# A state-space scan with gated feed-forward passes: the first unit's opening rebuilt, and later loads moved

## The chip, the cores and the metric

One core of a Trainium2 chip runs the whole program. The metric is the device time of one execution in microseconds (us); the time before is 367.1 us, the median of three runs. The engines are PE (matmul), ACT (activations), DVE and POOL (elementwise work), and SP, which here only issues copies. Each engine works through its own instructions in order; semaphores tie them together.

## The reference

Two layers run one after the other over `x` of 4 batches x 256 positions x 256 features. Each has a state-space mixer, driven by a second input `ctx` (4 x 256 x 128), and then a feed-forward part. For one batch the mixer computes, with 256 inner channels and 16 states:

```
xc    = conv1d(in_proj_w @ ctx, conv_w)      # 4 taps, each channel by itself, causal
u     = silu(xc + conv_b)
x_dbl = x_proj_w @ u                         # 8 rows for dt, 16 rows B, 16 rows C
delta = softplus(dt_proj_w @ x_dbl[:8] + dt_proj_b)
state = state * exp(delta * A) + (delta * u) * B      # a recurrence over the 256 positions
y     = (sum over states of state * C + D * u) * silu(layernorm(x))
```

`y` is added to `x`. The feed-forward part of layer 0 is a gated one with 1024 hidden features (`w_gate`, `w_up`, `w_down`); that of layer 1 has 8 experts of 176 hidden features, of which each token uses its best two (`w1`, `w3`, `w2`). All of it is in float32.

## The kernel before, in words

**Units and passes.** The mixer's projections are made per unit, a layer with one or two batches: `UNITS` has five, of which units 0 and 1 are one batch of layer 0 each and unit 2 is two batches of layer 1. The recurrence and the feed-forward part go by pass, a layer with one batch (`ORDER`, nine passes, the last two of them half as long). A pass has eight blocks `k`: two halves `h` of the channels, each in four groups `g` of 32 channels. A block has 4 x 256 columns (4 states a column group) on 128 partitions. For each block ACT makes the decays into PSUM (`decay`, L847, four activations, in two parts), POOL the products with B (`times_b`, L1184), DVE the scan (L993), and DVE or POOL the product with C (L1000 or L1197, as `C_ON_POOL` says); PE sums over the states (`sum_half`, L645) after every four blocks.

**The path from ctx to the first block.** `conv` (L613) does projection and convolution at once: DVE multiplies the taps into the projection (`scale_taps`, L1123), and each tap is one matmul on a shifted `ctxt`, four for each half. `conv_silu` (L766) makes `u`; for units in `BY_TANH` it is a tanh and a copy on ACT (L774, L777) and a product on DVE (`conv_u`, L1008). `project_x` (L624) and `keep_x` (L784) give B, C and the dt rows, `project_dt` (L634) the argument of softplus, which is computed as max(s, 0) + log(1 + exp(-|s|)) with a correction of rounding: `dt_abs`, `dt_exp`, `dt_ln`, `dt_more` on ACT (L792 to L823), and `val_chain` (L490) with the stages lost, log, delta, delta_u on DVE for unit 0 and on POOL for the others. Its last write, a memset (L522), lets SP copy `val` into `spread` (`fill`, L563), 16 copies for a pass, in which each channel is repeated over partitions. The rows of B and C go to DRAM (`store_bc`, L542) and come back repeated into `bcrep` (`load_rep`, L552).

**Queues.** SP issues all copies in one order: taps, parameters, dt projection, the first half of `x`, `ctx`, the rest of the taps and projections, the second half of `x`; then for each pass its rows and its `spread`; behind pass 0's the weights `wg`, `wu`, `wd`, behind pass 1's `w1`, `w3`, `w2`. Two loads are issued by ACT (L934, L935), none by POOL.

**The order of the work.** The table `SLOT` gives each step a slot, and every engine walks the slots upwards and issues its own steps. Scan `k` stands at slot `8k`, its decays eight slots earlier. The opening has negative slots. The PSUM banks follow from the same table (`bank_uses`, L276). Gate groups (`GATES`) normalise `x` and take SiLU (`gate_stats` on DVE, `gate_power` on POOL, `gate_silu` on ACT, L872, between two loads of an activation table). PE first clears the two sums with matmuls on zeros (L732).

Of the kernel before, what the change touches and what calls it, by code (L numbers as in the profile page):

```python
# [5 lines left out]
P = 128  # L6
# [9 lines left out]
TICK = 4  # L16
# [20 lines left out]
GATES = ((0, 1), (4, 5), (2,), (3,), (6,), (FIRST,))  # L37


def moe(p):  # L40
    return ORDER[p][0] == 1
# [51 lines left out]
def first_group(p):  # L93
# [3 lines left out]
HIDDEN_ON_POOL = ((0, 0, 1, 1),  # L97
# [7 lines left out]
                  (0, 0, 1, 1))  # L105
# [15 lines left out]
def silu_on_act(p):  # L121
# [12 lines left out]
BY_TANH = {2, 3, 4}  # L134
SLOT = {
    "make_a": (-134,),
    "constants": (-49,),
    "conv": (-135, -120, -114, -110, -69, -2, 32, 48, 59, 67),
    "conv_silu": (-137, -125, -65, -46, -22, -13, 39, 50, 54, 62),
    "conv_u": (-22, 9, 45, 52, 64, 68),  # L140
    "project_x": (-116, -29, 68, 184, 288),
    "keep_x": (-116, -7, 63, 185, 308),
    "project_dt": (-115, 20, 68, 210, 297),
    "dt_abs": (-116, -4, 69, 188, 313),
    "dt_exp": (-116, 8, 73, 193, 313),
    "dt_more": (19, 19, 77, 204, 314),
    "dt_ln": (-111, 30, 92, 216, 335),
    "lost": (-108, -49, 88, 206, 327),
    "log": (-96, -22, 90, 212, 338),
    "delta": (-89, -16, 91, 222, 352),  # L150
    "delta_u": (-88, -14, 91, 224, 357),
    "times_b": (-87, -79, -74, -64, -62, -54, -52, -11, -7, 4, 34, 74, 74, 84, 88, 92, 124, 128, 131, 139, 150, 151,
# [3 lines left out]
    "c_pool": (-53, -43, -43, -43, -43, -8, -8, 25, 25, 25, 25, 25, 25, 25, 117, 117, 144, 144, 155, 155, 155, 168,  # L156
# [1140 lines left out]
```

## Time and profile before

| | |
|---|---|
| median of 3 runs | 367.1 us (366.01 to 370.63) |
| the profiled execution | 371.45 us, span 368.6 us |
| PE busy | 322.0 us (87%), 1700 instructions |
| DVE busy | 287.1 us (78%), 402 |
| ACT busy | 262.2 us (71%), 561 |
| POOL busy | 273.8 us (74%), 212 |
| copies | 37.42 MB, mean 102 GB/s |

The busy share is a mean over stages with different limits. The stages are seen in the busy time by stretch, and the opening in the timeline of each engine. Times in the rows are from the span's start. The rows that the prediction uses stand in a section of their own.

### The profile page before, as it was taken

The numbers are of one execution on the slowest core, as the hardware profiler recorded it, in microseconds if no ns is written. First come the engines' busy times: TensorE is split into PE (matmuls) and PEld (weight loads), VectorE is DVE, ScalarE is ACT, GpSimd is POOL, SyncE is SP. The second block draws the span as 40 slices with busy tenths as digits, with TensorE's granted clock in tenths as the row PEclk, the third lists the DMA queues.
The fourth block names the chain that finished last, engine by engine and source line by source line (L and its number), as shares of the span: only waits on it lengthen the run. The fifth ranks groups of instructions, "written<-read, shape, count | busy, mean of one in ns | idle before, by whom it ended". The sixth has DMA issues, their size and how long they took to land.

```text
span 368.6 us, 5571 instructions
## 1 busy us (share of the span) xinstructions
PE 322.0 (87%) x1700; PEld 217.1 (59%) x1700; DVE 287.1 (78%) x402; ACT 262.2 (71%) x561; POOL 273.8 (74%) x212
## 2 busy tenths in 40 slices
PE   3877498649988989599889999999999999999996
PEld 2642143237666647345664667778877756776765
DVE  1170998899989979869998789989999779966130
ACT  2499998877756989868765889854687786743271
POOL 0117999999999999789974999999999467331211
PEclk9989599858999999889989999999999999999999
DMA  7369756963874530018332530078230114000000
GB/s 227 115 159 227 307 110 152 318 259 98 193 145 108 121 106 17 1 33 196 87 86 57 122 102 15 2 167 153 54 76 11 29 30 115 2 15 17 0 14 14
DMA packets 33437, 37.42 MB, mean 102 GB/s; under 512 B 3288, under 2 KB 31896, under 8 KB 32640
## 3 DMA queue, kind: packets, MB, share of 16 engines
q1 hardware_dynamic: 33120, 36.81, 38.7%
q10 hardware_dynamic: 288, 0.26, 0.3%
q8 instruction: 13, 0.21, 0.3%
q14 instruction: 16, 0.13, 0.1%
HBM read 18.97 MB, written 1.31 MB: 55 GB/s over the span
## 4 chain that ended last, share of the span: by engine, by line
PE 23%; POOL 19%; issue 8%; DVE 4%; ACT 4%; POOLq 0%; ACTq 0%; DVEq 0%
POOL ring L1184 9%; PE gen L696 8%; PE gen L727 4%; POOL ring L1197 4%; PE hp L696 3%; POOL hid L1204 3%; PE yps L645 2%; PE gen L716 2%; DVE ring L993 1%; ACT upc L921 1%; ACT hp L847 1%; POOL rstd L1213 1%; POOL val L508 1%; POOL val L503 1%; POOL val L518 1%
## 5 line engine op out<-in xcount | busy, mean ns | idle before, releaser
L1184 POOL TENSOR_TENSOR ring<-spread,bcrep 128x1024 f32<-128x1024 f32 (+2 forms) x72 | 151.4, 2118 | 4.5 <-DMA spread<-val 3.7
L847 ACT ACTIVATE hp<-spread,par 128x256 f32<-128x256 f32 (+2 forms) x288 | 115.5, 443 | 25.0 <-DVE ring L1000 16.3
L993 DVE TENSOR_TENSOR_SCAN hp<-hp,ring 128x1024 f32<-128x1024 f32 (+2 forms) x53 | 104.3, 1968 | 3.5 <-POOL ring L1184 2.0
L696 PE MATMUL gen<-w,xnt 128*128 128x352 f32 x216 | 74.1, 484 | 6.5 <-ACT upc L921 4.1
L1204 POOL TENSOR_TENSOR hid<-th,upc 128x352 f32<-128x352 f32 (+1 forms) x25 | 26.2, 1052 | 47.5 <-ACT upc L921 27.8
L696 PEld LDWEIGHTS gen<-w,xnt 128*128 128x128 f32 x216 | 39.7, 195 | 32.1 <-ACT upc L921 6.2
L1000 DVE TENSOR_TENSOR ring<-hp,bcrep 128x1024 f32<-128x1024 f32 (+1 forms) x53 | 56.0, 1057 | 0.8
L993 DVE TENSOR_TENSOR_SCAN ring<-hp,ring 128x1024 f32<-128x1024 f32 x19 | 43.3, 2282 | 3.9 <-ACT hp L847 3.9
L1197 POOL TENSOR_TENSOR ring<-ring,bcrep 128x1024 f32<-128x1024 f32 x19 | 44.7, 2356 | 0.0
L613 PE MATMUL gen<-ctxt,hid 128*128 128x512 f32 (+1 forms) x64 | 31.7, 658 | 12.9 <-DVE hid L1123 7.7
L727 PE MATMUL gen<-w,hid 128*128 128x256 f32 x176 | 39.9, 381 | 0.1
L645 PE MATMUL yps<-ring,par 128*32 128x256 f32 (+1 forms) x576 | 34.4, 382 | 2.4 <-POOL ring L1197 1.7
L727 PEld LDWEIGHTS gen<-w,hid 128*128 128x128 f32 x176 | 32.7, 190 | 6.3 <-ACT hid L931 1.0
L691 PE MATMUL gen<-xnt,wg 128*128 128x256 f32 x128 | 31.8, 400 | 1.8 <-ACT xnt L891 1.8
L691 PE MATMUL gen<-xnt,wu 128*128 128x256 f32 x128 | 31.1, 392 | 1.1 <-DVE th L1057 1.1
L613 PEld LDWEIGHTS gen<-ctxt,hid 128*128 128x128 f32 x64 | 15.1, 243 | 28.2 <-issue 27.1
L716 PE MATMUL gen<-wd,hid 128*128 128x256 f32 x128 | 28.9, 381 | 1.6 <-POOL hid L1204 0.8
L645 PEld LDWEIGHTS yps<-ring,par 128*32 128x32 f32 x576 | 18.5, 116 | 18.8 <-issue 13.5
L1057 DVE SCALAR_TENSOR_TENSOR th<-th,gen 128x352 f32<-128x352 f32 (+1 forms) x41 | 23.5, 577 | 7.2 <-ACT th L906 6.8
L691 PEld LDWEIGHTS gen<-xnt,wg 128*128 128x128 f32 x128 | 24.8, 199 | 7.1 <-ACT xnt L891 2.7
L691 PEld LDWEIGHTS gen<-xnt,wu 128*128 128x128 f32 x128 | 24.6, 196 | 7.3 <-issue 2.4
L906 ACT ACTIVATE th<-gen 128x352 f32<-128x352 f32 (+1 forms) x41 | 20.6, 507 | 11.3 <-PE gen L696 7.9
(118 smaller groups left out, 399.3 us busy)
## 6 DMA issues: line engine op xcount, KB each, us to landing
spread<-val SPq DMA_DIRECT2D x112, 128.0 KB, 2.3
bcrep<-bc_rows SPq DMA_DIRECT2D x32, 256.0 KB, 6.5
w<-w_t SPq DMA_DIRECT2D x3, 1408.0 KB, 8.7
spread<-val SPq DMA_DIRECT2D x32, 64.0 KB, 2.0
xs<-x SPq DMA_DIRECT2D x2, 512.0 KB, 7.5
wg<-w_gate_t SPq DMA_DIRECT2D x1, 1024.0 KB, 5.1
wu<-w_up_t SPq DMA_DIRECT2D x1, 1024.0 KB, 6.9
wd<-w_down_t SPq DMA_DIRECT2D x1, 1024.0 KB, 9.0
```

The costliest lines, as they stand in the source:

```text
L613: last = nc.tensor.matmul(ps[:, 0:L * nb], wconv[:, lay * HV + h, k, :], ctxt[:, b0:b0 + nb, k:k + L], start=(k == 0), stop=(k == DC - 1))
L645: last = nc.tensor.matmul(yps[GC * g:GC * (g + 1), h, 0:k], sely, states(ring[:, (NG * n + g) % NR], p, k)[:, m, :], start=False, stop=(m ...
L691: last = nc.tensor.matmul(ps[:, a * L:(a + 1) * L], w[:, k, (2 * j + a) * P:(2 * j + a + 1) * P], tokens(p)[:, k, :], start=(k == 0), stop ...
L696: last = nc.tensor.matmul(ps[:, 0:EC], tokens(p)[:, k, i * P:(i + 1) * P], w[:, k, EC * c:EC * (c + 1)], start=(k == 0), stop=(k == KX - 1))
L716: last = nc.tensor.matmul(ps[:, t * DX:(t + 1) * DX], hid[:, p % 2, k, t * P:(t + 1) * P], wd[:, k, :], start=(k == 0), stop=(k == HID // ...
L727: last = nc.tensor.matmul(ps[:, 0:DX], hidt[t][:, k, :], w2[:, k, :], start=(k == 0), stop=(k == NK - 1))
L847: ins = nc.scalar.activation(states(hp[k % 2][:], p, n)[:, m, :], spread[:, g, 0, h, 0:n], ACT.Exp, scale=aneg[:, a:a + 1])
L993: nc.vector.tensor_tensor_scan(by_b if c_on_pool(k) else tile, tile, by_b, 0.0, ALU.mult, ALU.add)\
L1000: nc.vector.tensor_tensor(states(ring[:, k % NR], p, step_of(p)), states(hp[k % 2][:], p, n)[:, :, n - step_of(p):n], rows_bc(p, 1), ALU.m ...
L1184: ins = nc.gpsimd.tensor_tensor(to, spread[:, g, 1, h, 0:n].unsqueeze(1).to_broadcast([P, NM, n]), rows_bc(p, 0), ALU.mult)
L1197: nc.gpsimd.tensor_tensor(tile, tile, rows_bc(p, 1), ALU.mult)\
L1204: nc.gpsimd.tensor_tensor(hidden_cols(p, j), buffer(th, first_group(p) + j, p), buffer(upc, pool_groups(p, j) - 1, p), ALU.mult).then_inc( ...
```

## The change

- **First unit's convolution.** Unit 0 is projected by one matmul for each half, with no taps in it; DVE applies the four taps in four steps (`conv_taps`) in `th`, and ACT takes SiLU from there.
- **Softplus of unit 0 by half.** The steps of `dt_abs`, `dt_exp`, `dt_ln` and of `val_chain` are made for one half of the channels at a time (`first_abs` to `first_delta`), under the table `natural_log_exp_and_others`; `spread` of pass 0 is filled by half, 32 copies of 64 KB.
- **Copies.** POOL issues eight copies that bring the rows of B and C for pass 0 (`load_first_rep`). `wg` stands behind the fills of pass 0, `wu` behind the rows of pass 1, `wd` and the second half of `x` behind the fills of pass 1. The opening loads have a new order; the parameters are split in two, and SP waits for the projection before it loads `x`.
- **PE's opening.** Eight matmuls on ones (`keep_warm`) before the first convolution, and eight more behind it with the two that open the sums.
- **Work that changes engine.** DVE makes the first product (`first_product`) and the value chain of unit 1, both POOL's before. Unit 1 takes the tanh form. One group of pass 0 and the two of pass 8 leave POOL for DVE; one product with C of pass 6 does too.
- **Order.** The gate group of passes 4 and 5 moves from second to fourth, and all slots are new.

```diff
-GATES = ((0, 1), (4, 5), (2,), (3,), (6,), (FIRST,))
+GATES = ((0, 1), (2,), (3,), (4, 5), (6,), (FIRST,))
...
-HIDDEN_ON_POOL = ((0, 0, 1, 1),
+HIDDEN_ON_POOL = ((0, 0, 1, 0),
...
-             (1, 0, 0, 0, 1, 1, 1, 0),
-             (0, 0, 1, 0, 0, 0, 0, 1),
-             (1, 0, 0, 1, 0, 1, 0, 0))
-BY_TANH = {2, 3, 4}
+             (1, 0, 0, 0, 1, 0, 1, 0),
+             (1, 0, 1, 0, 0, 0, 1, 1),
+             (1, 1, 0, 1, 1, 1, 0, 0))
+BY_TANH = {1, 2, 3, 4}
...
+            sync.dma_start(inp[:, 0:HV], in_proj_t[:, 0:HV]).then_inc(in_proj, 16)
+            sync.dma_start(par[:, 0:NPAR0], params[:, 0:NPAR0]).then_inc(in_par, 16)
+            sync.dma_start(dtp[:], dt_proj_t).then_inc(in_dtp, 16)
+            sync.wait_ge(in_proj, 16)
+            sync.dma_start(xs[:, 0:2 * TT], x[:, 0:2 * TT]).then_inc(in_x[0], 16)
+            sync.dma_start(par[:, NPAR0:], params[:, NPAR0:]).then_inc(in_par1, 16)
             for h in range(HV):
                 sync.dma_start(taps[:, h], conv_w[0:1, h].to_broadcast([P, DC, P])).then_inc(in_taps[h], 16)
...
+            def first_fill(h, g):
+                sync.wait_ge(first_du, 2 * (h + 1))
+                for i in range(NM):
+                    sync.dma_start(spread[GC * i:GC * (i + 1), g, :, h, :], val[GC * g:GC * (g + 1), :, h, 0:L])\
+                        .then_inc((spread_in, spread_half)[h][g], 16)
+
+            store_bc(0)
+            for g in range(NG):
+                first_fill(0, g)
+            store_bc(1)
+            for g in range(NG):
+                first_fill(1, g)
+            sync.dma_start(wg[:], w_gate_t).then_inc(in_ffn[0], 16)
+            load_rep(1)
...
+            def keep_warm(n):
+                pe.wait_ge(first_ones, 1)
+                for _ in range(n):
+                    nc.tensor.matmul(yps[:, 0, :], ones[:, 0:P], ones[:], start=True, stop=True)
+
+            def open_sums():
+                for h in range(HV):
+                    last = nc.tensor.matmul(yps[:, h, :], ones[:, 0:P], ones[:], start=(h == 0), stop=(h == HV - 1),
+                                            skip_group_check=True)
+                last.then_inc(y_opened, 1)
...
+                if i == 0:
+                    pe.wait_ge(in_ctx0, 16)
+                    pe.wait_ge(in_proj, 16)
+                    ps = claim(("conv", i, h))
+                    done(nc.tensor.matmul(ps[:, 0:L], inp[:, h, :], ctxt[:, 0, DC - 1:], start=True, stop=True),
+                         ("conv", i, h))
...
-            pe.wait_ge(zeros_set, 1)
-            for h in range(HV):
-                last = nc.tensor.matmul(yps[:, h, :], zeros[:, 0:P], zeros[:], start=(h == 0), stop=(h == HV - 1),
-                                        skip_group_check=True)
-            last.then_inc(y_opened, 1)
+            keep_warm(8)
...
+            keep_warm(8)
             for slot in SLOTS:
...
-            act.dma_start(inp[:, 0:HV], in_proj_t[:, 0:HV]).then_inc(in_proj, 16)
-            act.wait_ge(in_par, 16)
-            nc.scalar.activation(aneg, aneg, ACT.Exp).then_inc(a_exp, 1)
...
+                            nc.scalar.preload_act_table_set("natural_log_exp_and_others")
...
+            def conv_taps(h):
+                ps = full(dve, ("conv", 0, h))
+                dve.wait_ge(in_par, 16)
+                t = th[:, h, 0, :]
+                nc.vector.tensor_scalar(t, ps[:, 0:L], cw0[:, h, DC - 1:DC], None, ALU.mult).then_inc(taps_step, 1)
+                for d in range(1, DC):
+                    dve.wait_ge(taps_step, (DC - 1) * h + d)
+                    ins = nc.vector.scalar_tensor_tensor(out=t[:, d:], in0=ps[:, 0:L - d], scalar=cw0[:, h, DC - 1 - d:DC - d],
+                                                         in1=t[:, d:], op0=ALU.mult, op1=ALU.add)
+                    if d < DC - 1:
+                        ins.then_inc(taps_step, 1)
+                free(ins, ("conv", 0, h))
+
+            def make_pos(h):
+                dve.wait_ge(first_abs, h + 1)
+                ps = full(dve, ("project_dt", 0, h))
+                free(nc.vector.tensor_scalar(pos[:, h, 0:L], ps[:, 0:L], chan[:, 0, h, 1:2], 0.0, ALU.add, ALU.max),
+                     ("project_dt", 0, h))
+
+            def make_lost(h):
+                dve.wait_ge(first_exp, h + 1)
+                more, e = val[:, 1, h, 0:L], mag[:, h, 0:L]
+                nc.vector.tensor_scalar(more, e, 1.0, -1.0, ALU.add, ALU.add).then_inc(first_lost_step, 1)
+                dve.wait_ge(first_lost_step, 2 * h + 1)
+                nc.vector.tensor_tensor(more, e, more, ALU.subtract).then_inc(first_lost_step, 1)
+                dve.wait_ge(first_lost_step, 2 * h + 2)
+                wait_read(dve, ("project_dt", 0, h))
+                nc.vector.tensor_tensor(pos[:, h, 0:L], more, pos[:, h, 0:L], ALU.add).then_inc(first_lost, 1)
+
+            def make_delta(h):
+                dve.wait_ge(first_ln, h + 1)
+                dve.wait_ge(first_lost, h + 1)
+                delta = val[:, 0, h, 0:L]
+                nc.vector.tensor_tensor(delta, delta, pos[:, h, 0:L], ALU.add).then_inc(first_delta, 1)
+                dve.wait_ge(first_delta, h + 1)
+                nc.vector.tensor_tensor(val[:, 1, h, 0:L], delta, u[:, 0, h, 0:L], ALU.mult).then_inc(first_du, 1)
+                dve.wait_ge(first_du, 2 * h + 1)
+                nc.vector.memset(delta[:, 0:1], BIG).then_inc(first_du, 1)
+
+            def first_product():
+                dve.wait_ge(spread_in[0], 16 * NM)
+                dve.wait_ge(first_rep[0], 16 * NM)
+                nc.vector.tensor_tensor(ring[:, 0], spread[:, 0, 1, 0, :].unsqueeze(1).to_broadcast([P, NM, L]),
+                                        rows_bc(0, 0), ALU.mult).then_inc(first_times_b, 1)
...
+            def load_first_rep(q):
+                pool.wait_ge(bc_stored, 16)
+                for i in range(NM):
+                    src = bc_rows[0, :, 0:L].rearrange("(q m i) l -> i q m l", q=2, i=NM)[i:i + 1, q]
+                    pool.dma_start(bcrep[GC * i:GC * (i + 1), 0, q], src.to_broadcast([GC, NM, L]))\
+                        .then_inc(first_rep[q], 16)
```

## Rows read from the trace of the kernel before

**Rows 1.** Busy time by stretch: us, then PE, PEld, DVE, ACT, POOL, granted clock, DMA share.
```profile
30.00:150.00 120.00, 97.69 (x490) 61.01 (x488) 105.94 (x104) 98.71 (x195) 118.17 (x73) 0.90 0.60 162
...
200.00:366.00 166.00, 161.69 (x929) 118.14 (x927) 126.71 (x205) 111.43 (x261) 113.14 (x97) 1.00 0.22 51
```
**Rows 2.** Timeline of ACT, 0 to 50 us: start, us, instruction, count, idle before.
```profile
15.01 1.28 ACT L947 ACT_TABLE_LOAD   x1
...
16.30 0.38 ACT L784 ACTIVATE xdbl<-gen 40x256 f32<-40x256 f32 x1
...
17.46 0.91 ACT L792 ACTIVATE mag<-hp,par 128x256 f32<-128x256 f32 x2 [0.78 <-PE hp L634]
...
22.29 2.08 ACT L872 ACTIVATE sz<-xs,shift,rstd 128x256 f32<-128x256 f32 x4
...
31.87 0.69 ACT L774 ACTIVATE th<-gen,chanh 128x512 f32<-128x512 f32 x1
...
32.59 0.63 ACT L777 ACTIVATE th<-th 128x512 f32<-128x512 f32 x1
...
35.17 0.86 ACT L847 ACTIVATE hp<-spread,par 128x256 f32<-128x256 f32 x2
```
**Rows 3.** Timeline of DVE, 0 to 62 us.
```profile
19.40 0.87 DVE L500 TENSOR_SCALAR pos<-hp,par 128x256 f32<-128x256 f32 x2
...
22.46 0.69 DVE L518 TENSOR_TENSOR val<-val,u 128x512 f32<-128x512 f32 x1
...
23.22 0.06 DVE L522 MEMSET val<- 128x2 f32 x1
...
37.12 2.29 DVE L993 TENSOR_TENSOR_SCAN ring<-hp,ring 128x1024 f32<-128x1024 f32 x1 [3.12 <-ACT hp L847]
...
60.06 2.28 DVE L993 TENSOR_TENSOR_SCAN ring<-hp,ring 128x1024 f32<-128x1024 f32 x1
```
**Rows 4.** Timeline of PE, 0 to 62 us.
```profile
1.10 2.07 PE L732 MATMUL yps<-zeros 128*128 128x256 f32 x4 [1.10 <-POOL zeros L1221]
...
8.23 6.25 PE L613 MATMUL gen<-ctxt,hid 128*128 128x256 f32 x16 [5.06 <-DVE hid L1123]
...
16.73 1.12 PE L634 MATMUL hp<-xdbl,dtp 8*128 8x256 f32 x4 [0.61 <-ACT xdbl L784]
...
17.79 3.72 PE L613 MATMUL hp<-ctxt,hid 128*128 128x256 f32 x16
...
54.14 7.14 PE L613 MATMUL gen<-ctxt,hid 128*128 128x512 f32 x16
```
**Rows 5.** Timeline of POOL, 30 to 91 us.
```profile
30.07 13.89 POOL L1184 TENSOR_TENSOR ring<-spread,bcrep 128x1024 f32<-128x1024 f32 x6 [2.17 <-DMA spread<-val]
...
48.53 1.28 POOL L503 TENSOR_TENSOR val<-mag,val 128x512 f32<-128x512 f32 x1
...
65.51 2.35 POOL L1197 TENSOR_TENSOR ring<-ring,bcrep 128x1024 f32<-128x1024 f32 x1
...
90.52 0.10 POOL L522 MEMSET val<- 128x4 f32 x1
```
**Rows 6.** Timeline of SP, 16 to 35 us.
```profile
16.70 0.33 SPq L542 DMA_DIRECT2D bc_rows<-xdbl  x1
...
18.22 1.81 SPq L552 DMA_DIRECT2D bcrep<-bc_rows  x4
...
23.31 10.75 SPq L563 DMA_DIRECT2D spread<-val  x16
```
**Rows 7.** Timelines of ACT and DVE, 155 to 161 us.
```profile
155.73 1.28 ACT L872 ACT_TABLE_LOAD   x1
...
160.88 0.42 DVE L1017 TENSOR_TENSOR sz<-yps,sz 128x256 f32<-128x256 f32 x1 [2.86 <-PE yps L645]
```
**Rows 8.** Timeline of PE, the last transposes.
```profile
359.39 0.66 PE L707 MATMUL hp<-par,hid 128*128 128x128 f32 x4 [0.32 <-POOL hid L1204]
...
360.55 0.55 PE L707 MATMUL hp<-par,hid 128*128 128x128 f32 x3 [0.50 <-POOL hid L1204]
```

More of the change, by code:

```diff
@@ new lines @@
+    "conv_taps": (-153, -152),
+    "a_exp": (-136,),
+    "make_a": (-135,),
+    "conv": (-146, -142, -93, -57, -29, -26, 14, 22, 39, 41),
+    "conv_silu": (-152, -152, -103, -87, -26, -10, 22, 37, 47, 59),
+    "conv_u": (-105, -95, -24, -23, 38, 43, 60, 67),
+    "project_x": (-129, -57, 13, 180, 274),
+    "keep_x": (-150, -58, -4, 180, 287),
+    "project_dt": (-112, -24, 44, 184, 296),
+    "first_abs": (-130, -111),
+    "dt_abs": (-9, 69, 189, 313),
+    "first_exp": (-122, -109),
+    "dt_exp": (20, 70, 194, 314),
@@ L216, in indices @@
         return [(0,)]
+    if kind == "scale_taps":
+        return [(0,), (1,)]
+    if kind == "conv_taps":
+        return [(0, h) for h in range(HV)]
+    if kind.startswith("first_"):
+        return [(h,) for h in range(2)]
     if kind in ("conv", "conv_silu", "conv_u"):
         return [(i, h) for i in units for h in range(HV) if kind != "conv_u" or i in BY_TANH]
-    if kind in ("project_x", "keep_x", "project_dt", "dt_abs", "dt_exp", "dt_more", "dt_ln", "lost", "log", "delta", "delta_u"):
+    if kind in ("project_x", "keep_x", "project_dt"):
@@ L220, in indices @@
         return [(i,) for i in units]
+    if kind in ("dt_abs", "dt_exp", "dt_more", "dt_ln", "lost", "log", "delta", "delta_u"):
+        return [(i,) for i in units[1:]]
     if kind in ("gate_stats", "gate_aggr", "gate_power", "gate_silu"):
@@ L260 @@
 SLOTS = range(min(AT), max(AT) + 1)
-READER = {"conv": "conv_silu", "project_x": "keep_x", "project_dt": "dt_more", "turn_y": "add_y", "turn_x": "keep_xt",
+READER = {"conv": "conv_u", "project_x": "keep_x", "turn_y": "add_y", "turn_x": "keep_xt",
           "route": "top2", "gate": "silu", "up": "hidden", "turn_h": "keep_h", "down": "add_down"}
 def reader_of(kind, p, *at):
-    if kind == "conv" and p in BY_TANH:
-        return "conv_u", p, *at
+    if kind == "conv" and p == 0:
+        return "conv_taps", p, *at
+    if kind == "project_dt":
+        return ("dt_more", p) if p else ("first_pos", *at)
     if kind == "gate" and silu_on_act(p):
@@ L284, in bank_uses @@
         for kind, p, *at in AT.get(slot, []):
-            if kind not in READER or (kind == "down" and not moe(p) and at[0]):
+            if (kind not in READER and kind != "project_dt") or (kind == "down" and not moe(p) and at[0]):
                 continue
@@ L387, in build @@
             "lost_ready", "log_ready", "delta_ready", "du_ready"))
+        first_ones, taps_step, u_made = sem("first_ones"), sem("taps_step"), sem("u_made")
+        first_abs, first_exp, first_ln, first_pos = (sem(f"first_{n}") for n in ("abs", "exp", "ln", "pos"))
+        first_lost, first_delta, first_du, first_times_b = (sem(f"first_{n}") for n in ("lost", "delta", "du", "times_b"))
+        first_lost_step = sem("first_lost_step")
+        spread_half = [sem(f"spread_half{g}") for g in range(NG)]
+        first_rep = [sem(f"first_rep_{n}") for n in ("b", "c")]
         bc_stored = sem("bc_stored")
@@ L424, in block_of, with spread_of @@
             return (p, *divmod(r, NG))
+        def spread_of(p, h, g):
+            return (spread_half[g], 16 * NM) if p == 0 and h else (spread_in[g], 16 * NM * (p + 1))
         def group_use(n):
@@ L955, in _ @@
                         dt_ln(p)
-                    elif kind == "dt_more" and p > 0:
+                    elif kind == "dt_more":
                         dt_more(p)
```

297 lines of the change are left out of this document (163 added, 134 removed), and 12 rows, old and new, of the table SLOT.

## The prediction

> **What bounds the kernel now.** I read the busy time by stretch first. From 30 to 150 us POOL works 118.17 of 120 us and DVE 105.94; from 200 to 366 PE works 161.69 of 166 us at a granted clock of 1.00 [rows 1]. So two stages matter: up to about 150 the recurrence runs as fast as POOL makes products, with DVE close behind; after 200 PE works off what it was given, so the end comes earlier only by as much as PE gets its work earlier. Ahead of both lies an opening in which POOL and DVE have nothing. The timelines of that opening come next: the chain of the first unit puts its last write to `val` at 23.22 [rows 3], SP's first copies to `spread` start at 23.31 [rows 6], POOL's first product starts at 30.07 [rows 5], yet ACT makes the first decay only at 35.17 [rows 2] and the first scan starts at 37.12 [rows 3]: ACT, working in order, is last. The profiled execution took 371.45 us for a span of 368.6, 4.35 above the median of 367.1; I sum differences in the span and subtract them from the median.
>
> **The opening, walked with durations of before.** PE now starts with eight matmuls of 256 columns, 16 records. The bounds: 0.52 us a record as in the two clearing matmuls at 1.10, or 0.23 as at 17.79 [rows 4]; nearest are the 16 records at 8.23, 6.25 us [rows 4]. So PE is free at 7.35 (between 4.8 and 9.4). The two matmuls of the first convolution take 2 records each at 0.23, in place of 16 records: 7.9 and 8.4. DVE's eight tap steps read 256 columns of PSUM, as L500 does in 0.87 for two [rows 3], and each waits for the one before, 0.07 as between the last product and the memset [rows 3]: 8 x 0.5 = 4.0, to 11.9. SiLU of the second half, at 0.46 for 256 columns [rows 2], ends at 12.4. PE meanwhile has ten more matmuls in front of `project_x`, 20 records: 4.65 at 0.23 (7.8 at 0.39), to 13.0, so PE, not DVE, is late here. `project_x` then takes about 1.1, like the four records at 16.73 [rows 4], and `keep_x` 0.38: 14.4 where before had 16.68 [rows 2].
>
> `project_dt` starts at 14.45. The first absolute value came 0.73 after PE's start in before (17.46 against 16.73) [rows 2, 4]; so abs to 15.65, exp and log of one half 0.46 each, to 16.6, with no table load between. From the end of exp at 16.1, DVE's three steps of `make_lost` and two of `make_delta`, at the same 0.5, end at 18.6: **4.7 us** ahead of 23.31. The copies of one half are still 16, since rows of 64 KB replace rows of 128 KB: 10.75 us each time [rows 6], SP's issue time being the price. Two halves make SP busy from 18.6 to 40.1; behind that stand the gate weights, the rows for pass 1 (1.81 for four copies [rows 6]) and the up weights, to 43, and nothing needs SP until the value chain of unit 1 is done near 51.
>
> ACT is again what the first scan waits for. Between 16.6 and the first decay it still has, from rows 2: abs and exp of the second half 0.93, four table loads 5.1, tanh and copy of unit 1 1.85, log 0.46, `keep_x(1)` 0.38, four gate SiLUs 2.08, tanh and copy of unit 2 2 x 1.32, abs of unit 1 0.93: 14.4, to 31.0. PE gives the same: `project_x(1)` ends near 22, unit 2's convolution takes 7.14 as at 54.14 [rows 4], and 1.32 and 0.93 follow: 31.4. Two pairs of decays at 0.86 less overlap make 33.1. **First scan at 33.1, 4.0 earlier.** What left ACT's opening is the second gate SiLU group and its table loads; it comes back later (below).
>
> A row and a rule differ on the table loads: each is 1.28 us and the next activation starts right behind, 15.01 then 16.30 [rows 2]. The Trainium skill (ScalarE: Activation LUTs, What ACT_TABLE_LOAD costs) puts a switch at about 2.66 us, with a drain. By it the four loads would cost 5.5 us more and the first scan would come at 38.6, later than now; this trace shows no such drain, so I go by 1.28.
>
> **From the first scan to block 9.** DVE takes over the value chain of unit 1: four steps of 128x512 at 0.69 and a memset 0.06, 2.8 us [rows 3]. POOL's steps were 1.28 each [rows 5], 5.2 us saved there. DVE has no room in this stretch: scan 7 started at 60.06 and so ended at 62.35 [rows 3], 25.2 after the first scan began; now 25.2 + 2.8 from 33.1 is 61.1. POOL has given up its product of block 0 (2.32 [rows 5]) and the chain, reaches its `c_pool(7)` early and waits for scan 7: 61.1 instead of 65.51 [rows 5]. From there to the end of unit 2's chain at 90.52 it worked 25.0 us without a pause (15 instructions from the first to the last of these two [rows 5]); now the product of block 9 stands behind `c_pool(7)` too, 2.3 more, so 88.4: **2.1 earlier**. One group of pass 0 moves from POOL to DVE, 1.28 or so off POOL (its 128x512 form [rows 5]): **3.4 earlier** by 130. DVE gains 0.7 there and has idle time for it: of 120 us it idled 14.1, of which 6.4 before the first scan [rows 1, 3].
>
> **Late changes.** The gate group of passes 4 and 5 returns to ACT in mid-run: two loads and four SiLUs, 4.6 us in one piece [rows 2]. The gate group that began at 155.73 left DVE idle for 2.86 us [rows 7], the worst case; nothing if ACT has slack; I take 1.1. The last pass no longer goes through POOL; PE waited 0.32 and 0.50 for it [rows 8]: 0.8 off. The move of one `c_pool` of pass 6 lies under a busy PE [rows 1]: nothing, up to 1 if DVE is late. Down weights and the second half of x (1.5 MB) now stand ahead of w1, w3, w2 and of the store of unit 2's rows. That store is needed for block 16; the 4 us advance of pass 1's copies covers it, else about 1 us. The unused clearing operand and the reordered slots cost nothing by themselves.
>
> Sum: 3.4 + 0.8 - 1.1 = 3.1 off: span 365.5, and **364.0** against the median.
>
> **POOL-issued copies** are what no row shows: eight copies of the first rows of B and C, now issued by POOL. SP's cost 0.45 each [rows 6]; nothing excludes as much as a full POOL pass, 2.32 [rows 5]. POOL takes 1.28 for a form that DVE does in 0.69 [rows 3, 5], so by that ratio I take 0.85. At 0.85 they end near 25.6, with `gate_power` between, and POOL's first product starts at about 26, before it is needed at 33: no cost up to 1.3 each (then ACT's gate SiLU waits), and 1.95 (then POOL's own first product is late).
>
> **Rivals.**
> (A) The forecast, 364, own range 360 to 368: 0.40.
> (B) POOL's relief counts in full. POOL starts 4 us earlier and loses 2.3, 5.2 and 1.3 of work by 130, 12 in all; DVE can follow by 4.0 - 2.8 - 0.7 + its 7.7 idle, 8.2. With the tail 0.8: 358. For it: POOL without a gap from 30 to 150. Against: the walk has POOL waiting for scans 5 and 7. 0.34.
> (C) DVE is the bound throughout: the 4.0 gained is spent on the 3.5 moved to it, and the gate group takes the tail's gain: 367. 0.12.
> (D) Slower: the POOL-issued copies. They stand in POOL's queue ahead of `gate_power`, of all products and of the scans. Beyond 1.95 us each, every further us costs 8. From 364, 2% slower than the median is 10.4 away, so it decides from 3.3 each; at 3.5 the time is 376. Against: the highest row I found is 2.32. 0.14. The Trainium skill (SBUF — State Buffer, Who interferes with whom) says that POOL writes these copies' descriptors through a port that some DVE instructions lock; DVE works beside them here, and no row of this kernel shows such a copy.
>
> **The numbers.** Two per cent, 7.3 us, is about what a measurement of this kernel can tell from no change, as three runs spread over 4.6. Faster than 359.8 is B: 0.34. Within: A and C, 0.52. Slower than 374.4: D, 0.14. The range 355 to 373 holds A, B and C and leaves out D and 3 us beyond B's figure.
>
> **What would show it.** First copies to `spread` near 18.6; first scan near 33; scan 7 ending near 61; POOL idle before `c_pool(5)` and `c_pool(7)`; PE's first `project_x` near 13. The sum is wrong if PE's opening matmuls run at 0.39 a record to the second batch (3.2 later), if the POOL-issued copies take over 1.3, if unit 2's convolution runs at the slower of the two rates above (7.14 x 0.39/0.23, 4.9 later), or if the new order of the middle, which I priced only by its gate group, moves PE's start on its last 166 us of work by itself.

## The result, and the profile after

The changed kernel takes **370.81 us** (median of 20 runs, 368.85 to 373.27), the kernel before in the same job 368.79 (20 runs, 365.46 to 371.17): a ratio of 1.0076, interval 1.0052 to 1.0100. The ratio and its interval are made from the fast runs of both kernels, so they are not the quotient of the two medians. It is 0.8% slower, where I had forecast 364.0, 0.8% below the 367.1 shown. Both are within 2%, but the sign is the other one. The 367.1 was the median of three runs; with 20 the kernel before lies 1.7 higher. The profiled executions differ by less than the medians: span 369.1 against 368.6, both at a granted clock of 0.949. The profiled execution before, 371.45, is slower than each of the 20 runs; the one after, 370.89, lies at its median. So what is read against the profile before flatters the other kernels.

The opening came out as forecast. Line numbers from here on are those of the kernel whose row it is. PE and ACT after, 0 to 36 us [rows 2, 4]:
```profile
1.11 6.11 PE L644 MATMUL yps<-ones 128*128 128x256 f32 x16 [1.11 <-POOL ones L1363]
...
12.32 1.06 PE L682 MATMUL gen<-u,par 128*40 128x256 f32 x4
...
21.49 7.14 PE L668 MATMUL gen<-ctxt,hid 128*128 128x512 f32 x16
```
```profile
30.63 1.66 ACT L912 ACTIVATE hp<-spread,par 128x256 f32<-128x256 f32 x4
```
DVE after, 30 to 64 us [rows 3]:
```profile
32.32 2.29 DVE L1071 TENSOR_TENSOR_SCAN ring<-hp,ring 128x1024 f32<-128x1024 f32 x1 [1.53 <-ACT hp L912]
...
44.22 2.43 DVE L525 TENSOR_TENSOR val<-mag,val 128x512 f32<-128x512 f32 x1
46.57 2.28 DVE L1071 TENSOR_TENSOR_SCAN hp<-hp,ring 128x1024 f32<-128x1024 f32 x1
48.77 0.67 DVE L530 TENSOR_TENSOR val<-val 128x512 f32<-128x512 f32 x1
49.48 0.69 DVE L536 TENSOR_TENSOR val<-val,pos 128x512 f32<-128x512 f32 x1
...
51.22 0.68 DVE L540 TENSOR_TENSOR val<-val,u 128x512 f32<-128x512 f32 x1
51.97 0.06 DVE L544 MEMSET val<- 128x2 f32 x1
...
58.99 2.28 DVE L1071 TENSOR_TENSOR_SCAN ring<-hp,ring 128x1024 f32<-128x1024 f32 x1
...
63.16 2.30 DVE L1071 TENSOR_TENSOR_SCAN hp<-hp,ring 128x1024 f32<-128x1024 f32 x1 [0.92 <-ACT hp L912]
```
and scan 8 before:
```profile
63.27 2.30 DVE L993 TENSOR_TENSOR_SCAN hp<-hp,ring 128x1024 f32<-128x1024 f32 x1 [0.92 <-POOL ring L1184]
```
The first scan starts at 32.32 instead of 37.12. The value chain of unit 1 now stands among the scans; its first step takes 2.43 us, the others 0.67 to 0.69. Scan 8 starts at 63.16; before, at 63.27. So 4.8 us were won and are gone eight scans later.

SP after [rows 6], and below it what the DMAs issued from 40 to 50, from 50 to 63 and from 63 to 70 us took until they landed (the last number is the median from issue to landing):
```profile
13.92 0.33 SPq L567 DMA_DIRECT2D bc_rows<-xdbl  x1
17.99 10.37 SPq L593 DMA_DIRECT2D spread<-val  x16
...
29.02 11.21 SPq L593 DMA_DIRECT2D spread<-val  x16
40.28 0.59 SPq L602 DMA_DIRECT2D wg<-w_gate_t  x1
40.91 2.29 SPq L577 DMA_DIRECT2D bcrep<-bc_rows  x4
43.24 0.45 SPq L604 DMA_DIRECT2D wu<-w_up_t  x1
52.06 10.50 SPq L587 DMA_DIRECT2D spread<-val  x16
...
65.74 0.43 SPq L567 DMA_DIRECT2D bc_rows<-xdbl  x1
...
91.04 11.12 SPq L587 DMA_DIRECT2D spread<-val  x16
```
```profile
wg<-w_gate_t SPq DMA_DIRECT2D x1, 1024.0 KB, 5.4
bcrep<-bc_rows SPq DMA_DIRECT2D x4, 256.0 KB, 8.1
wu<-w_up_t SPq DMA_DIRECT2D x1, 1024.0 KB, 14.6
...
spread<-val SPq DMA_DIRECT2D x16, 128.0 KB, 5.1
...
bc_rows<-xdbl SPq DMA_DIRECT2D x1, 64.0 KB, 15.5
```
The up weights, issued at 43.24, land near 57.8, so the copies for pass 1 from 52.06 on find them still under way: a median of 5.1 us to landing (2.6 where the up weights were moved, below). POOL after [rows 5]:
```profile
15.70 2.41 POOL L1360 DMA_DIRECT2D bcrep<-bc_rows  x4 [14.54 <-DMA bc_rows<-xdbl]
...
46.06 2.80 POOL L1317 TENSOR_TENSOR ring<-spread,bcrep 128x1024 f32<-128x1024 f32 x1
55.04 2.36 POOL L1332 TENSOR_TENSOR ring<-ring,bcrep 128x1024 f32<-128x1024 f32 x1 [6.18 <-DVE ring L1071]
60.20 2.35 POOL L1317 TENSOR_TENSOR ring<-spread,bcrep 128x1024 f32<-128x1024 f32 x1 [2.80 <-DMA spread<-val]
62.51 2.34 POOL L1332 TENSOR_TENSOR ring<-ring,bcrep 128x1024 f32<-128x1024 f32 x1
...
90.91 0.10 POOL L544 MEMSET val<- 128x4 f32 x1
```
POOL, relieved of the chain, stands idle for 6.18 us behind DVE and 2.80 behind the copies; block 8's product starts at 60.20. Pass 2 has a second place where copies are waited for, by ACT. ACT after:
```profile
95.56 1.67 ACT L912 ACTIVATE hp<-spread,par 128x256 f32<-128x256 f32 x4 [2.21 <-DMA spread<-val]
98.47 1.67 ACT L912 ACTIVATE hp<-spread,par 128x256 f32<-128x256 f32 x4 [1.24 <-DMA spread<-val]
102.51 1.67 ACT L912 ACTIVATE hp<-spread,par 128x256 f32<-128x256 f32 x4 [2.37 <-DMA spread<-val]
```
These are three waits for copies, 5.8 us together; before, ACT had two there, of 1.04 and 0.93. By scan 20 the changed kernel is 1.9 us **behind**. Its copies for pass 2 were not late on the queue: they left at 91.04, right behind the last write of POOL's chain at 90.91. By stretch [rows 1], in the order us, PE, PEld, DVE, ACT, POOL, clock, DMA share:
```profile
30.00:150.00 120.00, 91.12 (x466) 58.04 (x467) 109.05 (x102) 94.21 (x187) 107.11 (x63) 0.87 0.63 165
200.00:366.00 166.00, 160.37 (x928) 117.69 (x926) 129.54 (x210) 109.11 (x254) 108.05 (x94) 1.00 0.23 51
```
POOL no longer bounds the first stretch (107.11 against 118.17); DVE works 3.1 us more. PE at the end [rows 8]:
```profile
359.95 0.60 PE L766 MATMUL hp<-par,hid 128*128 128x128 f32 x4
360.39 0.60 PE L766 MATMUL gen<-par,hid 128*128 128x128 f32 x4
360.98 0.55 PE L766 MATMUL hp<-par,hid 128*128 128x128 f32 x3
```
PE's waits for POOL are gone, as forecast.

### The profile page after: what moved, and what is told of

Read it like the earlier page. It is cut to its first block and busy times, and to the rows that moved or that the text cites. A ratio compares the mean times of both kernels' runs of the same rounds, so it can differ in the third digit from the quotient of the medians.

```text
span 369.1 us, 5679 instructions
## 1 busy us (share of the span) xinstructions
PE 323.8 (88%) x1720; PEld 220.2 (60%) x1720; DVE 301.5 (82%) x430; ACT 261.8 (71%) x560; POOL 266.5 (72%) x210
## 3 DMA queue, kind: packets, MB, share of 16 engines
q0 software_dynamic: 384, 1.05, 1.5%
## 5 line engine op out<-in xcount | busy, mean ns | idle before, releaser
L1317 POOL TENSOR_TENSOR ring<-spread,bcrep 128x1024 f32<-128x1024 f32 (+2 forms) x71 | 149.5, 2124 | 9.5 <-DMA spread<-val 9.3
L1071 DVE TENSOR_TENSOR_SCAN hp<-hp,ring 128x1024 f32<-128x1024 f32 (+2 forms) x54 | 106.6, 1975 | 5.9 <-ACT hp L912 4.1
L755 PEld LDWEIGHTS gen<-w,xnt 128*128 128x128 f32 x220 | 41.0, 197 | 30.4 <-ACT upc L986 5.9
L1332 POOL TENSOR_TENSOR ring<-ring,bcrep 128x1024 f32<-128x1024 f32 x18 | 42.5, 2363 | 6.3 <-DVE ring L1071 6.2
L1339 POOL TENSOR_TENSOR hid<-th,upc 128x352 f32<-128x352 f32 (+1 forms) x22 | 23.2, 1059 | 32.6 <-ACT upc L986 31.7
L1071 DVE TENSOR_TENSOR_SCAN ring<-hp,ring 128x1024 f32<-128x1024 f32 x18 | 41.1, 2281 | 2.8 <-ACT hp L912 2.0
L971 ACT ACTIVATE th<-gen 128x352 f32<-128x352 f32 (+1 forms) x43 | 21.8, 507 | 21.3 <-PE gen L755 12.0
L705 PE MATMUL yps<-ring,par 128*32 128x256 f32 (+1 forms) x576 | 33.1, 372 | 2.9 <-DVE ring L1080 1.4
L668 PE MATMUL gen<-ctxt,hid 128*128 128x512 f32 x48 | 23.8, 647 | 7.2 <-ACT pos L888 5.2
L777 PEld LDWEIGHTS gen<-wd,hid 128*128 128x128 f32 x128 | 23.9, 190 | 4.5 <-DVE xs L1124 1.0
```

The costliest lines, as they stand in the source:

```text
L668: last = nc.tensor.matmul(ps[:, 0:L * nb], wconv[:, lay * HV + h, k, :], ctxt[:, b0:b0 + nb, k:k + L], start=(k == 0), stop=(k == DC - 1))
L705: last = nc.tensor.matmul(yps[GC * g:GC * (g + 1), h, 0:k], sely, states(ring[:, (NG * n + g) % NR], p, k)[:, m, :], start=False, stop=(m ...
L755: last = nc.tensor.matmul(ps[:, 0:EC], tokens(p)[:, k, i * P:(i + 1) * P], w[:, k, EC * c:EC * (c + 1)], start=(k == 0), stop=(k == KX - 1))
L777: last = nc.tensor.matmul(ps[:, t * DX:(t + 1) * DX], hid[:, p % 2, k, t * P:(t + 1) * P], wd[:, k, :], start=(k == 0), stop=(k == HID // ...
L1071: nc.vector.tensor_tensor_scan(by_b if c_on_pool(k) else tile, tile, by_b, 0.0, ALU.mult, ALU.add)\
L1317: ins = nc.gpsimd.tensor_tensor(to, spread[:, g, 1, h, 0:n].unsqueeze(1).to_broadcast([P, NM, n]), rows_bc(p, 0), ALU.mult)
```

## The experiments

Theory 1: transfers ahead of the copies take the gain. Theory 2: DVE does, through the value chain. Theory 3: the new order of the middle and the end costs time. All runs are ratios to the kernel before on the same chip in the same job, that is, in one session of measuring. Where the gain goes is read from the starts of DVE's scans, as differences from before (span: of the profiled run, one for each kernel):

| scan | before | changed | weights later | chain on POOL | both | and early rows |
|---|---|---|---|---|---|---|
| 0 | 37.12 | -4.80 | -5.59 | -5.70 | -5.53 | -5.01 |
| 8 | 63.27 | -0.11 | -1.55 | -2.20 | -4.67 | -3.80 |
| 14 | 90.27 | +0.31 | -1.28 | -2.17 | -3.47 | -2.50 |
| 20 | 114.67 | +1.93 | +0.35 | +0.55 | +0.54 | -1.37 |
| 24 | 132.12 | +1.27 | -0.32 | -0.32 | -0.17 | -2.30 |
| 70 | 325.48 | +1.92 | +0.31 | +0.31 | +0.45 | -1.63 |
| span | 368.6 | +0.5 | -1.1 | -1.3 | -1.2 | -3.3 |

**Up weights behind the copies of pass 1.**
```
-            sync.dma_start(wu[:], w_up_t).then_inc(in_ffn[1], 16)
...
                 if p == 1:
+                    sync.dma_start(wu[:], w_up_t).then_inc(in_ffn[1], 16)
```


> The changed kernel with one edit: the up weights are issued behind the copies for pass 1 instead of ahead of them. Theory 1 (the copies of pass 1 are what took the opening's gain: they landed 4.7 us after issue behind 3 MB of loads): with 2 MB ahead of them they land in about 2.5 us, block 8's first product on POOL starts near 57 instead of 60.20, and scan 8 starts 0.9 earlier, near 62.2, when DVE is free. Theory 2 (DVE took it: the value chain of the second unit costs DVE 4.5 us there and scans 0 to 7 now take 28.95 us instead of 25.2): the same 62.2 at most, so at least 3.7 of the 4.8 us stay lost. Theory 3 (the end of the kernel doesn't follow scan 8 at all, only the new order of the middle and of the last passes): total unchanged. Total: 0 to -1 us against the changed kernel by theories 1 and 2.


370.17 us, ratio 1.0046 (1.0016 to 1.0076). The copies issued from 50 to 63 us land in 2.6:
```profile
spread<-val SPq DMA_DIRECT2D x16, 128.0 KB, 2.6
```
```profile
61.72 2.29 DVE L1071 TENSOR_TENSOR_SCAN hp<-hp,ring 128x1024 f32<-128x1024 f32 x1
```
DVE goes from its last small step into scan 8 with no wait. The opening of this run was 0.8 earlier by itself, so the edit gave 0.65 of the 1.44 by which scan 8 came earlier. DVE is next in line.

**Value chain of unit 1 on POOL**, ahead of the product of block 7 (slots 9 to 12).
```
-                    elif kind in ("lost", "log", "delta", "delta_u") and p == 1:
+                    elif kind in ("lost", "log", "delta", "delta_u") and p == 0:
                         val_chain(dve, nc.vector, p, kind)
...
-                    elif kind in ("lost", "log", "delta", "delta_u") and p > 1:
+                    elif kind in ("lost", "log", "delta", "delta_u") and p > 0:
                         val_chain(pool, nc.gpsimd, p, kind)
```


> The changed kernel with the value chain of the second unit back on POOL, ahead of POOL's product of block 7. POOL idles 9 us between 48.9 and 60.2 there. Chain on POOL 46.1 to 51.3 at 1.28 a step, so the copies of pass 1 start at about the same 51.3. Both theories: scan 7 ends 4 to 4.5 us earlier, near 57. Theory 1 (copies decide): block 8's product still starts at 59.5 to 60.2 and scan 8 at 62 to 62.5, gain lost again on the copies. Theory 2 (DVE decides): scan 8 near 58.7. Total: theory 2 with the end following scan 8, -4; theory 1, -0.5 to -1; theory 3 (end does not follow), 0.


370.24, ratio 1.0050 (1.0019 to 1.0080). DVE and ACT:
```profile
54.77 2.28 DVE L1071 TENSOR_TENSOR_SCAN ring<-hp,ring 128x1024 f32<-128x1024 f32 x1
...
61.07 2.30 DVE L1071 TENSOR_TENSOR_SCAN hp<-hp,ring 128x1024 f32<-128x1024 f32 x1 [3.05 <-ACT hp L912]
```
```profile
58.14 0.87 ACT L912 ACTIVATE hp<-spread,par 128x256 f32<-128x256 f32 x2 [4.05 <-DMA spread<-val]
```
Scan 7 ends at 57.05 as both theories said, and then DVE waits 3.05 for ACT, and ACT 4.05 for the copies: theory 1's course. (The opening was 0.9 earlier here.)

**Both.**


> Both edits: up weights behind the copies of pass 1, and the value chain of the second unit on POOL. Theories 1 and 2 together (two limits at nearly the same time): scan 8 near 58 to 59, some 4 us earlier than in the changed kernel, where each edit alone gives 1 or less. If the end follows scan 8: total -4 against the changed kernel. Theory 3 (PE's order of the last 170 us sets the end): total within 1 us of the changed kernel although scan 8 is 4 earlier.


368.99, ratio 1.0040 (1.0002 to 1.0077).
```profile
58.60 2.30 DVE L1071 TENSOR_TENSOR_SCAN hp<-hp,ring 128x1024 f32<-128x1024 f32 x1 [0.41 <-POOL ring L1317]
```
```profile
94.35 1.67 ACT L912 ACTIVATE hp<-spread,par 128x256 f32<-128x256 f32 x4 [4.51 <-DMA spread<-val]
```
DVE at scan 8, and ACT ahead of block 16. Scan 8 is 4.67 earlier than before the change, where each edit alone gave 1.6 to 2.2: two limits stood within 2 us of each other. Then the gain is lost a second time: block 16's copies come late, and at scan 20 the three kernels stand at the same +0.35 to +0.55. In the total none of the three is clear of the changed kernel's interval; what they show, they show in the scans.

**Early rows.** The store of unit 2's rows behind the rows of pass 1 instead of behind 5.7 MB, and the rows of pass 2 ahead of the up weights.
```
             load_rep(1)
+            store_bc(2)
...
                 if p == 1:
+                    load_rep(2)
```


> The kernel with both edits (up weights behind the copies of pass 1, value chain of the second unit on POOL), and a third: the store of the third unit's B and C rows goes right behind the rows of pass 1 instead of behind 5.7 MB of weights and x, and the rows of pass 2 are loaded ahead of the up weights. With both edits scan 8 came 4.7 us earlier than before the change, scan 14 still 3.5, scan 20 0.5 later; ACT waited 4.51 us for the copies of pass 2, which stood behind that pass's rows, and these behind the store that landed at 82. Theory 1b (these queued transfers are the second place where the gain goes): ACT's wait falls under 1 us, scan 16 comes near 94 instead of 96.8, scan 20 2 to 3 us earlier, total 2 us below the kernel with both edits. Rival 2b (the fixed order behind them, ACT waiting 3.6 us for the norm of pass 1, sets scan 20): scan 16 earlier, scan 20 and the total within 0.7 us.


367.14, ratio 0.9968 (0.9934 to 1.0003). Scan 20 is 1.9 earlier, and the end follows: rival 2b falls. Scan 16 came only at 96.2, not 94, as ACT still waited 2.8 us:
```profile
93.61 3.40 ACT L914 ACTIVATE hp<-spread,par 128x256 f32<-128x256 f32 x8 [2.79 <-DMA spread<-val]
```
Over the whole of pass 2 ACT waits 4.7 us for copies, with the first two edits alone 6.8. Early rows without those two edits were not run. As this job ran on another chip, the main ones were run again side by side:


> The changed kernel as it is, as the base for the three beside it. If the chip made the difference: 368 to 369, less than 0.5 us above the kernel before. If not: 370 to 371, 2 us above it.

> Up weights behind the copies of pass 1, value chain of the second unit on POOL. Theory 1: scan 8 near 58.5 to 59.5, scan 14 three us earlier than in the changed kernel, at scan 20 one to 1.5 us left, total 1 to 2 us below the changed kernel of this job.

> With early rows of pass 2 as well. Theory 1b: scan 20 three us earlier than in the changed kernel, total 3 to 3.7 us below it and 1.5 to 2 below the kernel before. If the chip made the difference: within 1 us of the kernel with both edits.


371.42 (1.0060; 1.0031 to 1.0089), 370.08 (1.0013; 0.9978 to 1.0047), 368.00 (0.9988; 0.9958 to 1.0018): 3.4 us come back by moving three transfers and one chain, and the intervals of the first and the last are apart. The chip did not make it. The profiles repeat the table: at scans 8, 20 and 24 the changed kernel stands at -0.49, +1.86 and +1.05, both edits at -3.82, +0.16 and +0.15, early rows at -4.17, -1.04 and -1.97. Scan 16 is no earlier with early rows here (96.92 against 96.84); the gain comes behind it, and ACT's waits in pass 2 go from 6.0 to 4.3 us.

**w3 and w2 behind the copies of passes 2 and 3 as well.**


> The kernel with early rows, and w3 and w2 loaded behind the copies of passes 2 and 3. Theory 1c: ACT's wait before block 16 falls from 2.8 to under 1 us, scan 16 near 95 instead of 96.2 to 96.9, total 0.5 to 1.5 us below the kernel with early rows (367.1 and 368.0 in two jobs), so 366 to 367 and below the kernel before. Rival: POOL's value chain of the third unit, which ends at 87.9, sets these copies; no change, within 0.5 us.


366.62, ratio **0.9940** (0.9920 to 0.9961), the one version that beats both kernels, by less than 1%. ACT ahead of block 16:
```profile
92.97 1.67 ACT L916 ACTIVATE hp<-spread,par 128x256 f32<-128x256 f32 x4 [1.48 <-DMA spread<-val]
```
ACT's wait before block 16 fell to 1.48, not under 1, and scan 16 stayed at 96.86. The profiled execution was the slowest of the nine (369.53). In the three profiles with w3 and w2 moved, the copies for pass 2 landed in a median of 2.5 to 2.6 us, and in five with early rows and these loads in front in 2.7 to 3.7. That the last 0.5 to 1.4 us of the total came from these loads is likely, not shown.

**Opening without PE's two batches of eight matmuls.**
```
-            keep_warm(8)
+            pe.wait_ge(first_ones, 1)
...
-                            keep_warm(8)
```


> The changed kernel without its two batches of eight matmuls ahead of and behind the first convolution; the rest as it is. If they keep the clock up as meant: granted clock of the first 40 us falls from 1.00 to between 0.85 and 0.92, unit 2's convolution takes more than 7.14 us, the first scan comes 1 to 3 us later than 32.3, total 0 to +1 us. If they only cost PE time: the first projection starts at 10 or earlier instead of 12.3, the first scan 1 to 2 us earlier.


368.63, ratio 1.0019 (0.9986 to 1.0052); run again beside the changed kernel, 369.17 against 371.42:


> The changed kernel without the two batches of eight matmuls in the opening. Theory 5a (copies and loads 2 us earlier, so that the up weights are in before the copies of pass 1 start): 1.5 to 2.2 us below the changed kernel of this job. If the chip made the difference: within 0.7 us of it.


PE in the first of the two:
```profile
9.37 1.39 PE L682 MATMUL gen<-u,par 128*40 128x256 f32 x4 [2.42 <-ACT u L825]
11.22 2.07 PE L692 MATMUL hp<-xdbl,dtp 8*128 8x256 f32 x4 [0.47 <-ACT xdbl L844]
13.22 5.44 PE L668 MATMUL hp<-ctxt,hid 128*128 128x256 f32 x16
```
The first projection starts 2.95 earlier, but unit 1's convolution takes 5.44 instead of 3.72 (granted clock 0.66 from 10 to 20 us, so partly at the lower of its two levels), and the first scan moves by 0.3. SP, however, starts its copies at 15.78 instead of 17.99 and issues the up weights at 40.06. In this profile the copies of pass 1 then landed in 2.6 us, which is the first experiment's result by another way; in the second the gain appeared only at scan 20, so the way is not settled. On top of early rows it showed no gain:


> The kernel with early rows of pass 2, up weights behind the copies of pass 1 and the value chain on POOL, and without PE's two batches of eight matmuls in the opening. Without them the changed kernel put its first copies to spread 2.2 us earlier (15.78 against 17.99), though its first scan hardly earlier, and was 2.2 us faster. Theory 5a (their cost came through SP: copies and loads all 2 to 3 us earlier, so the loads were out of the way of the copies of pass 1): with the loads already out of the way nothing is left to gain, total within 0.7 us of the kernel with early rows. Theory 5b (they cost PE time and the opening itself): 1.5 to 2 us faster than that kernel.


370.31 (1.0034; 1.0003 to 1.0064), in a job without the kernel with early rows, which had 0.9968 and 0.9988 in others. With w3 and w2 later as well:


> The same without PE's two opening batches. If these batches only delay SP's copies and loads: another 0.5 to 1.5 us less. If the opening without them suffers from a half clock (first scan up to 1.2 us later in some runs): 0 to 2 us more than with them.


368.06 (0.9980; 0.9955 to 1.0004) against 366.62.

**Extra matmuls on PE ahead of the first token transpose**, on top of both edits.
```
+                ps = claim(("turn_x", p))
+                if p == 0:
+                    for _ in range(10):
+                        nc.tensor.matmul(ps[:, 0:L], ones[:, 0:P], ones[:], start=True, stop=True)
                 pe.wait_ge(ffn_normed, tiles_before(p + 1))
-                ps = claim(("turn_x", p))
```
The edit also claims the PSUM bank ahead of the wait instead of behind it.


> The kernel with both edits, and ten extra matmuls of 128x128 by 256 columns (their result is overwritten) in the 5.8 us in which PE waits ahead of the first token transpose. In all runs so far the span falls 2.1 to 2.3 us for each 0.01 of mean granted clock; the kernels with the change run at 0.949 to 0.950 in the mean, the kernel before at 0.957. Theory 4 (the change makes PE idle where it was busy, near 60 to 76, and pays with the clock): granted clock from 72 to 84 rises from 0.5 to 0.6 to near 1.0, the first gate and up matmuls take 2 us less, mean clock of the runs 0.952 to 0.955, total 1 us less. Rival (that stretch is covered by the wait for the copies of pass 2): clock up there, total unchanged within 0.5 us.


369.87, ratio 1.0046 (1.0013 to 1.0079). The stretch from 70 to 80 us without and with them:
```profile
70.00:80.00 10.00, 7.37 (x20) 5.75 (x21) 9.47 (x6) 9.50 (x17) 9.92 (x7) 0.52 1.01 425
```
```profile
70.00:80.00 10.00, 7.71 (x36) 5.97 (x34) 9.78 (x6) 8.97 (x15) 9.92 (x7) 1.00 1.02 425
```
The granted clock of this stretch goes from 0.52, nearly all at the lower of its two levels, to 1.00, the upper, and the runs' mean clock from 0.949 to 0.961, and the ratio is no better than without them (1.0040, in another job): ACT waits 4.56 for the same copies. On top of early rows, in one job with them, the kernel came out 1.5 slower:


> All four edits together: early rows of pass 2 and the ten extra matmuls on top of the two. If the copies (1b) and the clock (4) each hide the other: 3 to 4 us below the kernel with both edits, near 365, and below the kernel before. If the order behind sets scan 20 (2b): within 1 us of the kernel with both edits.


368.68 (1.0015; 0.9979 to 1.0050) against 367.14, with intervals that overlap. So theory 4, the clock, falls for this stretch; others were not tried. Whether the matmuls cost anything is open.

**Two groups of the last pass back on POOL** (`HIDDEN_ON_POOL[8] = (0, 0, 1, 1)`, with the two `keep_up` steps that go with them put later), on top of early rows.


> The kernel with early rows, with two groups of the last pass back on POOL as in the kernel before. If PE waits again for POOL at the end, as the prediction had it (0.32 and 0.50): total 0.8 us more. If the last transposes are covered otherwise: no change, within 0.3 us.


370.02, ratio 1.0035 (1.0002 to 1.0068); its job gives no early-rows kernel to compare with, so the trace decides:
```profile
359.07 0.66 PE L768 MATMUL gen<-par,hid 128*128 128x128 f32 x4 [1.03 <-POOL hid L1341]
359.95 0.55 PE L768 MATMUL hp<-par,hid 128*128 128x128 f32 x3 [0.23 <-POOL hid L1341]
```
From scan 70 to the end of the span it takes 42.9 us, as before the change (43.1); in all profiles with the pass off POOL 41.4 to 41.7. That part is worth 1.2 to 1.5.

**Order of the middle.** The old slots from block 16 on, behind the new opening:


> The changed kernel up to slot 128 (block 16), with the slots of the kernel before from there on, the product with C of one block of pass 6 back on POOL and two groups of the last pass back on POOL; the gate group of passes 4 and 5 stays in mid-run where the change put it. Theory 3 (the new order of the middle and the last passes costs time by itself): blocks 34 to 36 and 64 to 70 lose their delays of 1.5 to 4 us, and the total falls by 1.5 to 3 us to that of the kernel before or below. Theories 1 and 2 (all is lost before block 9, the rest is neutral): total within 1 us of the changed kernel.


378.06, ratio 1.0260 (1.0213 to 1.0307). Theory 3 expected less time. But this measures a joint (5.6 us are lost between scans 32 and 34 alone, 2.1 in the changed kernel), not the old order: theory 3 has no run of its own. The gate group of passes 4 and 5 merged into its neighbours (`GATES = ((0, 1), (2, 4), (3, 5), (6,), (FIRST,))`):


> The kernel with early rows, with the gate group of passes 4 and 5 no longer a piece of its own in mid-run: its two parts go with the groups of pass 2 and of pass 3, which saves two table loads of 1.28 us and one wait of DVE and POOL; the SiLUs stay as many. If the group in mid-run costs 1.1 us, as the prediction had it: total 1 us less. If ACT has slack at 175 to 180 us: within 0.4 us. If the first group, now longer near 122, delays the scans there: up to 1 us more.


371.35, ratio 1.0073 (1.0042 to 1.0104). This kernel is the one with early rows and the merge. In its profile scan 20 is already 1.1 behind the kernel before, and the reason stands ahead of the merged groups, whose first step has its slot behind scan 18:
```profile
96.58 3.35 ACT L914 ACTIVATE hp<-spread,par 128x256 f32<-128x256 f32 x8 [7.04 <-DMA spread<-val]
```
ACT waits 7.04 us for block 16's copies, where it waited 2.79 and 4.07 in the two profiles without the merge: how late these copies land behind the loads of weights differs from one execution to the next. From scan 24 to scan 70 it loses 2.7 us where the changed kernel loses 0.65, but the second profile of both edits, without a merge, loses 2.2 there. So this run doesn't price the merge. All edits together:


> All that helped or should: early rows, up weights behind the copies of pass 1, value chain on POOL, no opening batches on PE, the gate groups merged, and w3 and w2 loaded behind the copies of passes 2 and 3, so that the 4.2 MB of weights don't stand in front of the copies of pass 2. Theory 1c (ACT's last wait of 2.79 us for the copies of block 16 comes from these loads): scan 16 one to two us earlier than the 96.2 of the kernel with early rows, total 1 to 3 us below it, near 365. If the order behind scan 18 sets the pace: within 0.7 us.


370.81, ratio 1.0067 (1.0039 to 1.0094). It differs by the merge alone from the kernel with 368.06 above, of another job and chip. Between scans 16 and 70 its profile loses 1.0 us more than that one's. That is the nearest to a price of the merge: longer pieces seem to cost more than one piece more.

## Why the prediction was wrong

- **Opening, right.** Projection 12.32 (13.0 forecast), first copies 17.99 (18.6), first scan 32.32 (33.1). Table loads 1.28 again with the next activation behind; the 0.85 for a POOL-issued copy was 0.60 (2.41 for four), so rival D had no ground.
- **DVE's queue, right in kind, a term too small.** Scan 7 ended at 61.27 (61.1 forecast), but from a scan 0 that was 0.8 earlier: the eight scans took 28.95 us, not 28.0, and the chain's own steps 4.5, not 2.8. The reason is L525 at 2.43, with both inputs in SBUF, while POOL worked from 43.75 to 48.86; POOL's product beside it took 2.80 instead of 2.35. With POOL idle the same step takes 0.68 (last section); its cost depends on what POOL is doing when it starts.
- **The failed step: "nothing needs SP until the value chain of unit 1 is done near 51".** SP's issue time was counted, not the time until the transfers land. SP was free, the queue was not: 3 MB issued from 40.28 to 43.69 were under way until 57.8, and the copies for pass 1 landed in 5.1 us. POOL waited 2.80 for them ahead of block 8's product, and so began `c_pool(7)` at 62.51, not 61.1; a wait of 1.17 us for DVE's statistics followed at 72.99. "88.4: 2.1 earlier" became 90.91, 0.4 later. The forecast's step needed both limits away: with the up weights moved and the chain on POOL, unit 2's chain ends at 86.85 and, run again, at 87.71. In the language of the rivals, C held up to scan 8, with transfers in the place it gave to the gate group.
- **A small print term that was the second loss.** "The 4 us advance of pass 1's copies covers it, else about 1 us": the store of unit 2's rows, issued at 65.74, landed 15.5 us later. In the changed kernel this is hidden, as the copies for pass 2 wait for POOL's chain until 90.91 anyway; once the first loss is undone it costs its place. Early rows then give 1.9 and, run again, 1.2 us back at scan 20, and 2.1 in both at scan 24: 2.0 to 2.3 us are won there, of the 3.4 forecast. Between scans 14 and 20 the kernel loses 1.6 us against before and with early rows still 1.1 to 1.9; what takes these is open.
- **Late changes.** Forecast 1.1 lost for the gate group and 0.8 won at the end; measured 0.65 lost between scans 24 and 70 (1.92 less 1.27; 0.63 in the second profile of the changed kernel) and 1.4 won behind scan 70. Net 0.75 won in these profiles, so theory 3 is not where their time went. The 2.86 us that the prediction laid to the gate group stand in [rows 7] as DVE's wait for PE, not for ACT.
- **The coupling, right in the table, not firm.** Whatever stood at scan 24, the profiled kernels of the table end 0.8 to 1.0 better against before than they stood there: what was missing at 132 us was missing at the end. The sum forecast 3.4 won there, and 1.27 was lost. Two other profiles don't follow: both edits run again, and the best version, lose 2.2 and 1.9 us between scans 24 and 70 where the table's kernels lose 0.6 to 0.7. Why is open.
- **A sum.** Rival B's 4, 2.3, 5.2 and 1.3 make 12.8, not 12; its time comes from DVE's 8.2, so nothing hangs on it.

The rest, from +0.5 in the profiled runs to +2.0 in the medians, goes with the clock: in the kernel before the span falls by 2.2 us for each 0.01 of mean granted clock (a line through its 154 runs beside the experiments, clocks of 0.949 to 0.967), and it ran at 0.956 in the mean, the changed kernel at 0.949 (32 runs); at 0.953 the two lines give spans of 367.3 and 368.5. That is how the runs lie, not a cause: raising the clock in one stretch gained nothing.

## What to carry to other kernels

A queue that issues nothing is not a free queue: for each transfer moved behind another, walk when it *lands*, and what small urgent copy is issued in that time. Before you move work to an engine to make room elsewhere, see whether that engine is the one that runs without gaps in that stretch. If two limits lie within 2 us of each other, undoing one shows little; undo both before you call either innocent.

## What the runs showed of the hardware

- L525, a DVE step with two SBUF inputs, took 2.43 us beside a working POOL, and 1.38, 1.44, 2.29 and 2.79 in four other profiles of the same step, always ending 0.55 us after the POOL step that ran when it started (46.65 after 46.10 here); in one profile where POOL idled, it took 0.68. A POOL product begun meanwhile took 2.80 instead of 2.35. The Trainium skill (SBUF — State Buffer, Who interferes with whom) has such a pair share a port that only one of them holds at a time; the rows agree. The prediction had cited that section for the POOL-issued copies, where nothing showed.
- Small copies issued behind 3 MB took 5.1 us to land (3.0 to 4.0 in three other profiles with that order), 2.6 with 1 MB moved out of their way. The Trainium skill (DMA: Bandwidth & Descriptors, Queues, rings and completion order) says that each DMA engine takes descriptors in the order of its ring; this agrees.
- PE's first 16 records took 5.14 to 6.60 us in kernels with the same opening. The first scan mostly moved with them (5.7 us earlier than before with 5.17, 4.3 with 6.60), but in one profile not (4.1 with 5.14).
